# Another order at the start of a four-layer fused kernel: input loads behind the mask planes, first kernels ahead of the masks' products

## What was changed

The four loads of the first chunk of x are issued behind the four loads of the mask planes instead of ahead of them. On TensorE `kernels(0)` comes ahead of `w2(0)`. In the `first_...` functions a wait is written only where its semaphore hasn't yet been waited for to that value by one of these functions.

```diff
             sp.dma_start(vec[:, :], vecs).then_inc(ld["vec"], 16)
-            load_x(0, first=True)
             sp.wait_ge(sem["zeros"], 1)
...
                 sp.dma_start(planes[:, 1, half], masks_n[:, half]).then_inc(sem["masks"][i], 16)
+            load_x(0, first=True)
...
+            seen = {}
+
+            def reached(name, value):
+                if seen.get(name, 0) < value:
+                    pe.wait_ge(sem[name], value)
+                    seen[name] = value
+
             def first_main(o, k):
 
-                pe.wait_ge(sem["x1_lo"], k + 1)
-                pe.wait_ge(sem["m1_lo"], k + 1)
+                reached("x1_lo", k + 1)
+                reached("m1_lo", k + 1)
                 if k == 0:
-                    pe.wait_ge(sem["m1_lo"], o + 1)
+                    reached("m1_lo", o + 1)
                     if o < 2:
-                        pe.wait_ge(sem["k_copied"], o + 2)
+                        reached("k_copied", o + 2)
                 main(M1, xhl, (o,), (k,))
...
-            w2(0), kernels(0), w2(1), w2(2), weight_scales(), adapters(8), adapters(9), w2(3), conv(0, 0, True)
+            kernels(0), w2(0), w2(1), w2(2), weight_scales(), adapters(8), adapters(9), w2(3), conv(0, 0, True)
```

More of the change, by code:

```diff
@@ L1362, in lora @@
                         ).then_inc(done, 1)
+            seen = {}
[3 more added lines that the diff above has]
+                    seen[name] = value
             def first_main(o, k):
-                pe.wait_ge(sem["x1_lo"], k + 1)
-                pe.wait_ge(sem["m1_lo"], k + 1)
+                reached("x1_lo", k + 1)
+                reached("m1_lo", k + 1)
                 if k == 0:
-                    pe.wait_ge(sem["m1_lo"], o + 1)
+                    reached("m1_lo", o + 1)
                     if o < 2:
-                        pe.wait_ge(sem["k_copied"], o + 2)
+                        reached("k_copied", o + 2)
                 main(M1, xhl, (o,), (k,))
             def first_ranks():
-                pe.wait_ge(sem["w_lo"], 2)
-                pe.wait_ge(sem["x1_lo"], KD)
+                reached("w_lo", 2)
+                reached("x1_lo", KD)
                 rank_rows(0)
             def first_lora(o):
-                pe.wait_ge(sem["hg_lo"], 1)
+                reached("hg_lo", 1)
                 lora(BW, sem["z_ready"], (o,))
             def first_condition(o, k):
-                pe.wait_ge(sem["x2_lo"], k + 1)
+                reached("x2_lo", k + 1)
                 if k == 0:
-                    pe.wait_ge(sem["x2_ready"], o + 1)
-                    pe.wait_ge(sem["w_lo"], 3)
+                    reached("x2_ready", o + 1)
+                    reached("w_lo", 3)
                 main(Wc, xhl, (o,), (k,))
             def first_own_ranks():
-                pe.wait_ge(sem["x2_lo"], KD)
+                reached("x2_lo", KD)
                 own_ranks()
             def first_own_adapter(o):
-                pe.wait_ge(sem["hbm_lo"], 1)
-                pe.wait_ge(sem["bg_lo"], HC)
+                reached("hbm_lo", 1)
+                reached("bg_lo", HC)
                 own_adapter(o)
@@ L1402, in first_query @@
                 if k == 0:
-                    pe.wait_ge(sem["c_sum"], j + 1)
-                    pe.wait_ge(sem["w_lo"], 4)
-                pe.wait_ge(sem["c_lo"], k + 1)
+                    reached("c_sum", j + 1)
+                    reached("w_lo", 4)
+                reached("c_lo", k + 1)
                 query_row(j, k)
             def first_experts():
-                pe.wait_ge(sem["w_lo"], 5)
-                pe.wait_ge(sem["c_lo"], KD)
+                reached("w_lo", 5)
+                reached("c_lo", KD)
                 expert_rows()
             def first_result(o):
-                pe.wait_ge(sem["qk_ready"], o + 1)
-                pe.wait_ge(sem["w_lo"], 6)
-                pe.wait_ge(sem["c_lo"], KD)
+                reached("qk_ready", o + 1)
+                reached("w_lo", 6)
+                reached("c_lo", KD)
                 main(Wf, chl, (o,))
             def first_result_lora(o):
-                pe.wait_ge(sem["hw_lo"], 1)
-                pe.wait_ge(sem["w_lo"], 7)
+                reached("hw_lo", 1)
+                reached("w_lo", 7)
                 lora(Bm, sem["r_ready"], (o,))
```

## What the kernel has to compute

```python
# layer 0: a state-space kernel K (32 heads x 512), a causal convolution by it
P = dtA[:, :, None] * jnp.arange(length, dtype=jnp.float32)
K = 2.0 * jnp.einsum('hn,hnl->hl', Ct, jnp.exp(P)).real
kf = jnp.fft.rfft(K, n=n)
uf = jnp.fft.rfft(u, n=n)
y = jnp.fft.irfft(uf * kf[None], n=n)[..., :Lq]
y = y + u * D[:, None]
...
# layer 1: the weight from 8 positive and 8 negative mask planes of 512 x 512
digits = pos_masks.astype(jnp.float32) - neg_masks.astype(jnp.float32)
W = jnp.einsum('k,koi->oi', coeffs, digits) / scale
y = jnp.einsum('bti,oi->bto', x, W)
...
x = x + _L0_ffn_ref(_L0_cond_ref(x, ..., itok_B_78_3631), ...)
x = x + _L1_ffn_ref(_L1_cond_ref(x, itok_B_0_7, ...), ...)
x = x + _L2_ffn_ref(_L2_cond_ref(x, itok_B_0_23, ...), ...)
x = x + _L3_ffn_ref(_L3_cond_ref(x, L3_cond_weights, itok_B_0_15), ...)
```

## Baseline

| | us |
|---|---|
| median of 3 runs | 441.34 |
| lowest, highest | 440.08, 443.75 |
| profiled execution: its time, its span | 442.66, 440.8 |
| busy: TensorE matmul, VectorE, ScalarE, GpSimd | 400.3, 337.5, 181.1, 83.9 |

### Profiler output for the unedited kernel

The page is one execution under the profiler, slowest core; times in us unless marked ns, Lnnn a source line. Parts: engine busy times, 40 slices in busy tenths (PEclk is TensorE's granted clock), DMA queues, the critical chain, the costliest instruction groups (busy, mean ns, idle before and its releaser), DMA issues.

```text
span 440.8 us, 7802 instructions
## 1 busy us (share of the span) xinstructions
PE 400.3 (91%) x3016; PEld 207.8 (47%) x3016; DVE 337.5 (77%) x755; ACT 181.1 (41%) x289; POOL 83.9 (19%) x92
## 2 busy tenths in 40 slices
PE   0388796799989999999999999999999999999994
PEld 0244243354644555466465546545554655344441
DVE  7879997799977877798876779887778743565564
ACT  2748696546253641125564111656412153221211
POOL 0002185000111300110310012037710000034333
PEclk9999899999998999999999999999999999999999
DMA  7978648872010252201114120111330000098662
GB/s 226 420 218 330 144 126 173 299 247 69 1 25 15 25 150 75 95 2 27 25 25 144 71 95 0 24 24 34 97 109 0 1 1 1 0 192 167 160 151 95
DMA packets 57325, 45.04 MB, mean 102 GB/s; under 512 B 41264, under 2 KB 43344, under 8 KB 56656
## 3 DMA queue, kind: packets, MB, share of 16 engines
q1 hardware_dynamic: 56144, 42.28, 33.9%
q0 software_dynamic: 1152, 2.36, 2.1%
HBM read 30.92 MB, written 4.28 MB: 80 GB/s over the span
## 4 chain that ended last, share of the span: by engine, by line
PE 62%; DVE 21%; DMA 6%; ACT 4%; issue 4%; SPq 2%; POOL 1%; POOLq 0%; DVEq 0%; ACTq 0%
PE out L1169 35%; PE row L1169 9%; PE misc L1169 6%; PE row L1260 6%; PE row L1162 3%; DMA mid<-masks_n 3%; DVE mid L880 3%; DMA qT<-row_integers 3%; DVE mid L881 2%; DVE row_tiles L840 2%; DVE small L830 2%; ACT mid L526 1%; DVE row_tiles L839 1%; PE turned L1169 1%; DVE mid L890 1%
## 5 line engine op out<-in xcount | busy, mean ns | idle before, releaser
L1169 PE MATMUL row<-row_tiles,X 128*128 128x512 f16 x192 | 44.4, 380 | 1.1 <-DVE X L995 1.1
L1169 PE MATMUL out<-Wqk,mid 128*128 128x512 f16 x192 | 44.7, 387 | 0.4 <-DVE mid L963 0.2
L1169 PE MATMUL out<-mid,M 128*128 128x512 f16 x192 | 44.4, 380 | 0.5 <-DVE mid L890 0.3
L1169 PE MATMUL out<-mid,Wc 128*128 128x512 f16 x192 | 43.1, 380 | 0.0
L1169 PE MATMUL out<-mid,Wf 128*128 128x512 f16 x192 | 43.1, 379 | 0.0
L377 POOL TENSOR_TENSOR small<-small,cst 128x1 f32<-128x1 f32 x16 | 5.0, 312 | 190.5 <-DVE small L827 153.0
L414 POOL TENSOR_TENSOR mid<-mid,gamma_row 128x512 f32<-128x512 f32 x16 | 20.3, 1268 | 95.7 <-DVE mid L1148 95.7
L507 ACT ACTIVATE row_tiles<-row_tiles,cst,small 128x512 f32<-128x512 f32 x32 | 25.8, 806 | 25.1 <-DVE small L832 24.8
L385 POOL TENSOR_TENSOR row_tiles<-row_tiles,b_row 128x512 f32<-128x512 f32 x16 | 21.1, 1328 | 58.9 <-DVE row_tiles L870 58.8
L1260 PE MATMUL row<-toeplitz,x_in_chunk 128*64 128x512 f32 (+3 forms) x224 | 32.1, 437 | 0.0
L1169 PEld LDWEIGHTS row<-row_tiles,X 128*128 128x128 f16 x192 | 18.5, 98 | 24.7 <-DVE X L995 2.1
(11 more groups left out here) (244 smaller groups left out, 765.1 us busy)
## 6 DMA issues: line engine op xcount, KB each, us to landing
toeplitz<-s_kernels SPq DMA_DIRECT2D x14, 512.0 KB, 4.1
x_in_chunk<-xT SPq DMA_DIRECT2D x16, 256.0 KB, 5.1
out<-mid SPq DMA_DIRECT2D x16, 256.0 KB, 2.6
X<-w SPq DMA_DIRECT2D x2, 1024.0 KB, 10.8
mid<-masks_p SPq DMA_DIRECT2D x2, 1024.0 KB, 12.9
mid<-masks_n SPq DMA_DIRECT2D x2, 1024.0 KB, 15.3
Wf<-AsN SPq DMA_DIRECT2D x1, 1024.0 KB, 7.7
X<-Wc SPq DMA_DIRECT2D x1, 1024.0 KB, 10.0
```

The costliest lines, as they stand in the source:

```text
L1169: last = P.matmul(o, lhsT(a), rhs(b), start=start and n == 0, stop=stop and n == NP)
```

## Forecast, written ahead of the run

The prediction took the start to be bound by a chain of waits through TensorE's order of work. 441.3 less 2.2 (kernels first) less 0.2 (waits left out) gives 438.9 us; forecast 439.0 us, range 437.0 to 441.2.

## Measured

Change in run time: -0.48%.

| | before | after |
|---|---|---|
| median, us (19 runs each) | 440.48 | 438.76 |
| lowest, highest, us | 438.58, 443.75 | 437.30, 440.36 |
| ratio of after to before, 95% interval | | 0.9952 (0.9935 to 0.9969) |
| profiled execution: its time, its span, us | 442.66, 440.8 | 438.02, 436.2 |

The ratio is worth about 2.1 us of 440.48 (440.48 x 0.0048), the medians differ by 1.7 us, and the two profiled spans by 4.6 us. So the pair of traces overstates the gain, and a part of what it shows must come and go from run to run.

A forecast was written before the change was run, and what follows sets the result against it.

The forecast's parts named there:

- The kernels' products can start at 21.14 us: Start of the span, TensorE: VectorE's factors are ready by then, so products put ahead of the masks' run from about 21.15 us.
- Skip term, write and Toeplitz loads come some 2.2 us earlier: Start of the span: ScalarE's copy starts near 22.4 instead of 24.58 us, and what follows it moves 2.2 us earlier.
- the way to a slower kernel: Load queue: x loads share it with kernels' write and Toeplitz loads, first convolution starts some 3 us later, giving 444 us.
- Most of the gain should last: After the start: VectorE leads the chain from 25 us for most of the next 60 us, keeping most of 2.2 us.
- The waits left out were met already: First chunk on TensorE: 27 matmuls take 5.83 us, 216 ns each, so leaving out waits was given 0.2 us.

## Review

### Why the time was forecast well and its mechanism was not

The forecast was 439.0 us (437.0 to 441.2), a gain of 2.2 us from the first kernels' products coming earlier and 0.2 us from the waits left out. Measured were 438.76 us and a ratio of 0.9952 (0.9935 to 0.9969). The forecast counted from 441.34 us, the median of 3 runs; against the 440.48 us of 19 runs the gain is 1.7 to 2.1 us.

**The main cause.** The gain comes from the waits left out, but not from the time they took. They shorten TensorE's program by 33 instructions, 25 of them ahead of the first chunk's `g1` (the next chunk's products with its integer rows, woven into the first chunk). By that a 16 KB load of instructions, which falls near 129 us, moves out of the way of two transposing loads of those rows, for which `g1` waits. Where it overlapped them, one landed after 3.9 to 4.5 us instead of 2.4 us. The stretch around it, from the first chunk's first query product to its first result product, took 15.59 us instead of 13.79 us, means of four traces each: 1.80 us, or 1.14 us without the one trace in which the clock fell too. With 26 met waits put back near 16 us, where they left the start of the first kernels' products at 21.12 us, and the new order kept, the kernel took 440.47 us, a ratio to before of 0.9998 (0.9978 to 1.0017). With no wait left out and 64 added between the products, which moves that load ahead of the transposes, it gained: 439.46 us, ratio 0.9967 (0.9951 to 0.9984). So the place of the load is shown to decide; how much of the 1.7 to 2.1 us it makes is known only from one trace of each kernel.

**"The kernels' products can start at 21.14 us": right.** They started at 21.12 us, and VectorE's skip term came at 22.60 instead of 24.99 us, 2.39 us earlier where 2.2 us were forecast. The masks arrived in time.

**"Skip term, write and Toeplitz loads come some 2.2 us earlier": this is the step that failed.** The kernels' write to HBM was issued 2.4 us earlier but landed at the same time: it took 4.0 us to land instead of 1.6 us, and the Toeplitz loads, which wait for it, were issued at 26.87 against 26.90 us. It stands behind the rest of the first loads on the same queue, whichever comes last. With the x loads in their old place and only TensorE's order changed, the Toeplitz loads were issued at 26.92 us; with the x loads behind the write it landed after 1.9 us. The forecast asked whether the x loads end before the Toeplitz rows and didn't count them against the write ahead of those rows. It named this contention only as the way to a slower kernel. The overlap took the gain back and cost nothing more.

**"Most of the gain should last": wrong.** GpSimd's part of the first normalization waits for row loads further on in the same queue; in before, after and six other versions it started between 37.7 and 37.9 us, whatever was done at the start. VectorE's lead fell to 0.38 us at 38.80 us and 0.14 us at 55.07 us. With the x loads alone moved the kernel took 440.72 us (ratio 0.9996, 0.9972 to 1.0020), with only TensorE's order changed 440.82 us (1.0019, 0.9994 to 1.0044): neither gains.

**"The waits left out were met already": right, and 0.2 us for them was the mis-sized term.** From the first chunk's first product to its first query product the traces of before, of after and with 64 waits added took 41.67, 41.67 and 41.78 us: a met wait between these products costs nothing that shows. As a cost they were worth 0; as places in the program they were worth 1.1 to 1.8 us by the traces. Left out alone, they gave 439.11 us and a ratio of 0.9982 (0.9958 to 1.0006), 0.8 us and not clear of nothing. So a term that should have been 0 (2.2 us) and one that was too small (0.2 us) made up nearly the right sum, by luck.

**Whose instructions they are.** The trace before counts 19 packets of kind "instruction" on queue 8 with 0.31 MB, 16 KB each. It doesn't write which engine they are for. But between one of them and the next, from 109 to 226 us, TensorE starts 217 to 284 instructions, 253 on average, and VectorE 18 to 62. In all eight traces the packet near 129 us comes when TensorE has started 1,718 to 1,740 instructions, and changing TensorE's instructions alone moves it. So it is read as part of TensorE's program. The Trainium skill, "Advanced Engine Details and Errata", section "ISA Cache", says of an engine's instruction cache that its lines are 16 KB or 256 instructions. The trace fits, with 16 KB in each packet and 253 instructions from one to the next.

**How it delays a transpose.** The instruction packet took 6.0% of 16 engines' time in the window of 1.0 us from 128.8 us before the change, which is 0.96 us of one engine, and the burst beside it has a tail of 10 GB/s, far below the 200 GB/s of the full burst. A landing is reported in sixteen steps: of the late transpose fifteen came by 128.88 us and the last at 130.97 us, and in the other three overlaps too one step alone was late, by 1.5 to 1.9 us. The Trainium skill, "DMA: Bandwidth & Descriptors", section "Why a DMA increments its semaphore by 16 and not by 1", says that each engine a DMA runs on adds one to the semaphore behind its own data, and that only the full sixteen means that all of it landed. By that the one late step is one late engine. The same page, section "Queues, rings and completion order", says that a DMA engine serves its queues in turn by whole packets. The trace fits, but no view names the engine of a packet, so that the late engine is the one with the instruction packet is the likely reading and not shown.

**The traces overstate.** Of 4.6 us between the two profiled executions, 3.76 us (17.56 less 13.80) are this one stretch. In the trace of before TensorE idled 2.04 us and then ran below the full clock (granted 0.70 on average from 129.4 to 135 us, between its levels of 1.2 and 2.4 GHz; 1.00 in after over the same time). With only TensorE's order changed it idled 1.87 us at this place, the granted clock stayed 1.00, and the stretch was 1.86 us shorter. The other three overlaps cost 0.7 to 1.9 us.

**What stays open.** With the waits left out and the x loads moved behind the kernels' write the median was 441.07 us, although its one trace shows no overlap and a span of 436.8 us; it was the fastest of its 12 runs. The mean granted clock of those 12 runs was 0.983, after the change 0.987; what lowered it isn't known. Another stretch varies between the traces: from the first product of `g2` (further products of the quantized rows, near 78 us) to the next layer's first product took 4.58 us in after, 4.79 us in before and 5.4 to 7.2 us in the other six. The clock differs there: granted 1.00 from 75 to 90 us in before and after and 0.77 to 0.92 in the six. Why it fell in these isn't shown.

### What to carry to other kernels

Work pulled forward at the head of a kernel is worth only what the later loads of the same queue allow: look for the wait that ends last further on, and count bytes that are moved behind one consumer as standing ahead of the next. Where an edit that costs or saves nothing moves the time by half a per cent, look at the "instruction" packets in the DMA view beside the latency-critical small transfers before the edit is believed to be the reason: here 64 useless waits gained 0.3% and 26 others took the 0.5% of the change away. Such a gain hangs on how many instructions stand ahead of it, and the next edit may lose it again. One trace of each kernel also mixes in what varies from run to run: this pair showed 4.6 us where the medians differ by 1.7 us.

### What the runs showed of the hardware

A 16 KB load of instructions that overlapped a DMA transpose of 128 KB near 129 us made it land after 3.9 to 4.5 us instead of 2.4 us in four traces of four, and four traces without overlap had 2.4 us; one of the sixteen steps of the landing was late and fifteen were not. The same overlap cost nothing where nothing waited: near 151 us before and 146 us after, a transpose with a packet inside it landed after 3.9 us, with 64 waits added all transposes from 140 to 160 us landed in 2.4 us, and from the first result product to the end all three took 297.7 to 297.8 us. Waits already met, 64 of them between matmuls of 216 ns, cost no time that the trace shows (41.78 us for a stretch of 41.67 to 41.78 us without them). The row loads near 38 us landed at about the same time whatever the order of the loads ahead: GpSimd, which waits for the last of them, started at 37.74 to 37.94 us in all eight traces.
